# Down projection by one level of Strassen's scheme, with the sums of H on GpSimd

## The edit

The step of the MLP becomes 256 tokens by 256 hidden channels (two blocks, `j` and `j + 6`), so that a batch is two halves of six steps. In each step a quadrant of H is 128 hidden channels by 128 tokens, and a quadrant of w_out is 128 hidden channels by 192 output channels. Seven products of quadrant sums take the place of eight products of quadrants, each again as three f16 matmuls. GpSimd makes the five sums or differences of H that Strassen's scheme needs, ScalarE makes their high parts, VectorE their low parts and those of the two plain quadrants. The seven products have a place each in four banks, two to a bank; the first matmul of a pair of places is 384 columns wide, with zeros for the second place. At the end of each half VectorE combines the seven places into the four quadrants of the output in seven operations (`final`), instead of four for each batch. The combination for the second half of a batch stands at step 1 of the next batch, that for the first half at step 7. The sums of w_out are made before the MLP. The normalised x1 has two buffers instead of four tiles.

```diff
+PROD_ORDER = (M5, M4, M3, M2, M7, M6, M1)
+PLACE = {M5: 0, M4: 1, M3: 2, M2: 3, M7: 4, M6: 5, M1: 6}
+FREED_BY = {M5: 3, M4: 3, M3: 4, M2: 4, M7: 6, M6: 6, M1: 7}
...
+            def sum_h(c):
+                i = c % GBUF
+                pool.wait_ge(gelu_done, 2 * c + 2)
+                if c >= GBUF:
+                    pool.wait_ge(h_lo, 2 * (c - GBUF + 1))
+                h, g = h32[i], hsum[i]
+                pool.tensor_tensor(g[:, M1 - 2], h[:, 0, 0], h[:, 1, 1], ALU.add).then_inc(h_summed, 1)
+                pool.tensor_tensor(g[:, M6 - 2:M7 - 1], h[:, :, 1], h[:, :, 0], ALU.subtract).then_inc(h_summed, 1)
+                pool.tensor_tensor(g[:, M5 - 2:M2 - 1], h[:, 0], h[:, 1], ALU.add).then_inc(h_summed, 1)
...
-            for key in sorted(AT):
-                for i in AT[key]:
-                    work(i)
+            for n in range(NBATCH):
+                for m in range(MT):
+                    for i in AT[n, m, 0]:
+                        work(i)
+                    sum_h(n * MT + m)
+                    for i in AT[n, m, 1]:
+                        work(i)
...
+            def split_sums(c):
+                i = c % HBUF
+                dve.wait_ge(hsum_hi, c + 1)
+                dve.scalar_tensor_tensor(h16[i][:, 1, 2:N_PROD], hsum[c % GBUF], up[:, 2:3], h16[i][:, 0, 2:N_PROD],
+                                         ALU.mult, ALU.subtract).then_inc(h_lo, 1)
...
-            def final(n):
-                p = n % 2
-                for t in range(TPB):
-                    dve.wait_ge(down_done, (n * MT + MT - 1) * TPB + t + 1)
-                    dve.scalar_tensor_tensor(x3[:, p, t], bank[2 + t][:, 0:C], down[:, 1:2], x3[:, p, t],
-                                             ALU.mult, ALU.add).then_inc(out_done, 1)
+            def final(half_batch):
+                n, th = half_batch // 2, half_batch % 2
+                out4 = x3[:, n % 2, 2 * th:2 * th + 2].rearrange("p t (h c) -> p (t h) c", h=2)
+                start, end = (half_batch + 1) * MH * N_PROD - N_PROD, half_batch * N_FINAL
+                same, cross = out4[:, 0:4:3], out4[:, 1:3]
+                plus, minus = down[:, 1:2], down[:, 2:3]
+                for i, (needs, by, part, to) in enumerate((
+                        (4, minus, acc[:, 0:4:3], same), (4, plus, acc[:, 0:2], cross), (4, plus, acc[:, 1:3], same),
+                        (4, plus, acc[:, 2:4], cross), (6, minus, acc[:, 4], out4[:, 0]), (6, plus, acc[:, 5], out4[:, 3]),
+                        (7, plus, acc[:, 6:7].to_broadcast([P, 2, CH]), same))):
+                    dve.wait_ge(down_done, start + needs)
+                    if i >= 2:
+                        dve.wait_ge(out_done, end + (i if i == N_FINAL - 1 else i - 1))
+                    dve.scalar_tensor_tensor(to, part, by, to, ALU.mult, ALU.add).then_inc(out_done, 1)
...
-                    split_h(n, m)
+                    split_h(n * MT + m)
+                    split_sums(n * MT + m)
                     if m == 1 and n >= 1:
-                        final(n - 1)
+                        final(2 * n - 1)
+                    if m == MH + 1:
+                        final(2 * n)
                     for i in AT[n, m, 1]:
                         work(i)
...
+            def sums_high(c):
+                i = c % HBUF
+                act.wait_ge(h_summed, 3 * c + 3)
+                if c >= HBUF:
+                    act.wait_ge(down_done, (c - HBUF + 1) * N_PROD)
+                act.activation(h16[i][:, 0, 2:N_PROD], hsum[c % GBUF], ACT.Copy, scale=up[:, 2:3]).then_inc(hsum_hi, 1)
...
+                    for a in range(2):
+                        if c >= GBUF and a == 0:
+                            act.wait_ge(h_lo, 2 * (c - GBUF) + 1)
+                            act.wait_ge(h_summed, 3 * (c - GBUF + 1))
+                        act.activation(h32[c % GBUF][:, a].rearrange("p t n -> p (t n)"), bank[0][:, a * 2 * P:(a + 1) * 2 * P],
+                                       ACT.Gelu, bias=bin_sb[:, j + a * MH:j + a * MH + 1],
+                                       scale=down[:, 0:1]).then_inc(gelu_done, 1)
                     for half in range(2):
                         for i in AT[n, m, half]:
                             work(i)
                             if i.kind == LO:
                                 o1_high(i.n, i.part)
+                        if half == 0:
+                            sums_high(c)
...
             def mm_down(n, m):
                 c = n * MT + m
-                pe.wait_ge(h_lo, c + 1)
-                for t in range(TPB):
-                    if m == 0 and n >= 1:
-                        pe.wait_ge(out_done, (n - 1) * TPB + t + 1)
+                th, j = m // MH, m % MH
+                half_batch = 2 * n + th
+                pe.wait_ge(h_lo, 2 * c + 2)
+                for o in PROD_ORDER:
+                    if j == 0 and half_batch >= 1:
+                        pe.wait_ge(out_done, (half_batch - 1) * N_FINAL + FREED_BY[o])
+                    opens, at = j == 0 and PLACE[o] % 2 == 0, PLACE[o]
+                    closes = j == MH - 1 and (PLACE[o] % 2 == 1 or o == M1)
                     for part in range(3):
                         s, w = ((0, wout_hi), (0, wout_lo), (1, wout_hi))[part]
-                        mm = pe.matmul(bank[2 + t][:, 0:C], h16[m % HBUF][:, s, t * P:(t + 1) * P], w[:, m],
-                                       start=(m == 0 and part == 0), stop=(m == MT - 1 and part == 2))
+                        dst, moving = acc[:, at], w[:, j, o]
+                        if opens and part == 0 and o != M1:
+                            dst, moving = acc[:, at:at + 2], wout_hi_all[:, o::MH * N_PROD - o]
+                        mm = pe.matmul(dst, h16[c % HBUF][:, s, o], moving, start=opens and part == 0, stop=closes and part == 2)
                     mm.then_inc(down_done, 1)
```

More of the change, by code:

```diff
@@ L35 @@
 HBUF = 3
+GBUF = 2
+MH = MT // 2
+CH = C // 2
+N_PROD = 7
+M3, M4, M1, M6, M7, M5, M2 = range(N_PROD)
+PROD_ORDER = (M5, M4, M3, M2, M7, M6, M1)
+PLACE = {M5: 0, M4: 1, M3: 2, M2: 3, M7: 4, M6: 5, M1: 6}
+FREED_BY = {M5: 3, M4: 3, M3: 4, M2: 4, M7: 6, M6: 6, M1: 7}
+N_FINAL = 7
 W_STEPS = KT * MT // 4
@@ L40 @@
 W_TOP = 512.0
-H_TOP = 16384.0
+H_TOP = 8192.0
 Y_SCALE = 2.0 ** 8
@@ L121, in prologue @@
         if s >= 6:
-            spare += [(WO, i, 0) for i in range((s - 6) * 6, (s - 5) * 6)]
+            spare += [(WO, i, 0) for i in range((s - 6) * 4, (s - 5) * 4)]
         n = len(items)
@@ L132, in prologue @@
     out += [(IH, g - 2, 0), (VS, g - 2, 0), (X3, 0, 0), (LO, g - 1, 2), (IH, g - 2, 1), (VS, g - 2, 1), (LO, g - 1, 3)]
[L133 to L137, removed]
+    out += [(L2, g - 1, 0), (L2, g - 1, 1), (L1, g, 0), (WO, 8, 0), (WO, 9, 0), (L1, g, 1), (LO, g, 0)]
+    out += [(WT, 0, 0), (L2, g - 1, 2), (LO, g, 1), (WT, 1, 0), (L2, g - 1, 3), (WO, 10, 0), (WO, 11, 0), (WO, 12, 0)]
+    out += [(L1, g, 2), (LO, g, 2), (WT, 2, 0), (L1, g, 3), (IH, g - 1, 0), (VS, g - 1, 0), (WO, 13, 0), (WO, 14, 0), (LO, g, 3), (L2, g, 0)]
+    out += [(WT, 3, 0), (IH, g - 1, 1), (VS, g - 1, 1), (L2, g, 1), (VLH, 0, 0), (WO, 15, 0), (WT, 4, 0), (L2, g, 2)]
+    out += [(WO, 16, 0), (WO, 17, 0)] + [(L2, g, 3), (WT, 5, 0), (IH, g, 0), (VS, g, 0), (IH, g, 1), (VS, g, 1)]
     n = PER_IMG + 1
@@ L365, in metaformer @@
         up = sb("up", [P, 3])
-        down = sb("down", [P, 2])
+        down = sb("down", [P, 3])
         inv = sb("inv", [P, 3])
@@ L401, in metaformer @@
         v3 = region_in[:, 2 * x16_size:2 * x16_size + TPB * C].rearrange("p (t c) -> p t c", t=TPB)
[L402 to L405, removed]
+        x3s = region_in[:, 2 * x16_size:2 * x16_size + TPB * C].bitcast(F16).rearrange("p (s t c) -> p s t c", s=2, t=TPB)
+        h32 = [region_out[:, i * NT:(i + 1) * NT].rearrange("p (a t n) -> p a t n", a=2, t=2) for i in range(GBUF)]
+        h32_4 = [region_out[:, i * NT:(i + 1) * NT].rearrange("p (q n) -> p q n", q=4) for i in range(GBUF)]
+        hsum_at = GBUF * NT
+        hsum = [region_out[:, hsum_at + i * g_size:hsum_at + (i + 1) * g_size].rearrange(
+            "p (o n) -> p o n", n=P) for i in range(GBUF)]
+        h16_at = hsum_at + GBUF * g_size
+        h16 = [region_out[:, h16_at + i * op_size:h16_at + (i + 1) * op_size].bitcast(F16).rearrange(
+            "p (s o n) -> p s o n", s=2, n=P) for i in range(HBUF)]
+        x3n_at = h16_at + HBUF * op_size
+        x3n = region_out[:, x3n_at:x3n_at + 2 * C].rearrange("p (t c) -> p t c", t=2)
         stats3 = sb("stats3", [P, TPB, 6])
@@ L409, in metaformer @@
         rstd3 = sb("rstd3", [P, TPB])
-        bank = [ctx.enter_context(nc.psum_tensor(f"bank{i}", [P, 512], F32)) for i in range(8)]
+        banks_0_1 = [ctx.enter_context(nc.psum_tensor(f"bank{i}", [P, 512], F32)) for i in range(2)]
+        acc_banks = ctx.enter_context(nc.psum_tensor("acc_banks", [P, 4, 512], F32))
+        acc = acc_banks[:, :, :].rearrange("p b (h c) -> p (b h) c", h=2)[:, :, 0:CH]
```

(83 more changed lines are left out.)

68 lines of the change are left out of this document (42 added, 26 removed).

## The computation

```python
x = x + L0_conv(ln_c(x))     # rfft2, two block-diagonal complex layers with GELU, softshrink, irfft2
t = to_tokens(x)             # 16384 tokens x 384
h = gelu(ln_t(t) @ in_weight.T + in_bias, approximate=False)    # 16384 x 1536
t = t + h @ out_weight       # 1536 x 384
```

## Baseline

| what | value |
|---|---|
| time, median of 3 runs | 2107.54 us (2105.37 to 2108.66) |
| profiled execution: its own time / span | 2110.6 us / 2108.8 us |
| TensorE matmuls busy | 1998.4 us, 95% of the span |
| VectorE busy | 1187.8 us, 56% |
| ScalarE busy | 855.7 us, 41% |
| GpSimd busy | 166.7 us, 8% |
| chain that ended last, by engine | PE 84%, DMA 4%, SyncE's queue 3%, DVE 3%, ACT 2% |
| of it the up projection, line 1307 | 33% of the span |
| of it the down projection, line 1319 | 33% |
| granted TensorE clock after 400 us | 0.99 to 1.00 of full speed |
| statistics of x1, 128x384 (VectorE, line 889) | 545 ns for each tile |
| their aggregation (VectorE, line 894) | 155 ns for each tile |
| reciprocal root on GpSimd (lines 681, 683, 685) | 212, 1008 and 198 ns for each batch |
| high part of x1, 128x384 (ScalarE, line 1084) | 511 ns for each tile |

### One profiled run, no edit

How to read it: one execution, slowest core, us unless ns; L and a number is a source line. 1 busy time by engine, 2 the same in 40 slices (tenths; PEclk the granted TensorE clock), 3 DMA queues, 4 the chain that set the end, 5 groups by cost and what they waited for, 6 DMA issues and landing times.

```text
span 2108.8 us, 34482 instructions
## 1 busy us (share of the span) xinstructions
PE 1998.4 (95%) x13732; PEld 1114.9 (53%) x13732; DVE 1187.8 (56%) x2370; ACT 855.7 (41%) x1417; POOL 166.7 (8%) x293
## 2 busy tenths in 40 slices
PE   3685999999999999999999999999999999999999
PEld 1564445555555446556555456555555545555554
DVE  7577675556556675455566555555445444545543
ACT  6566554444443444344455334344344222222221
POOL 2235120000000120000011000000000000000000
PEclk8798999999999999999999999999999999999999
DMA  8766363433334563243443344332333222222320
GB/s 270 207 192 182 123 202 98 121 97 95 100 100 114 165 181 85 91 128 110 112 140 121 105 120 124 87 94 84 104 98 91 61 60 61 60 60 60 72 64 31
DMA packets 236428, 235.66 MB, mean 112 GB/s; under 512 B 118232, under 2 KB 227946, under 8 KB 236268
## 3 DMA queue, kind: packets, MB, share of 16 engines
q1 hardware_dynamic: 234644, 233.43, 38.8%
q10 hardware_dynamic: 1624, 0.03, 0.0%
HBM read 106.79 MB, written 75.50 MB: 86 GB/s over the span
## 4 chain that ended last, share of the span: by engine, by line
PE 84%; DMA 4%; SPq 3%; DVE 3%; ACT 2%; issue 2%; POOL 1%; DVEq 0%; ACTq 0%; POOLq 0%
PE bank L1307 33%; PE bank L1319 33%; PE bank L1155 9%; PE bank L1219 4%; PE bank L1145 4%; DMA l1in<-gf 2%; SPq L538 2%; DMA region_in<-x3s 1%; SPq L610 1%; DVE stats L744 1%; ACT stage_x L990 1%; ACT x3s L1084 0%; SPq L528 0%; DVE y L793 0%; POOL rstd L671 0%
## 5 line engine op out<-in xcount | busy, mean ns | idle before, releaser
L1319 PE MATMUL bank<-wout_hi,region_out 128*128 128x384 f16 x3072 | 813.7, 327 | 1.8 <-DVE x L926 1.8
L1307 PE MATMUL bank<-region_in,win_hi 128*128 128x512 f16 x2304 | 688.4, 380 | 21.0 <-DMA region_in<-x3s 19.2
L1129 ACT ACTIVATE region_out<-bank,bin_sb,down 128x512 f32<-128x512 f32 x384 | 298.1, 776 | 763.1 <-PE bank L1307 761.8
L1319 PE MATMUL bank<-wout_lo,region_out 128*128 128x384 f16 x1536 | 500.9, 326 | 0.0
L1319 PEld LDWEIGHTS bank<-wout_hi,region_out 128*128 128x128 f16 x3072 | 300.2, 98 | 269.6 <-issue 73.0
L1307 PE MATMUL bank<-region_in,win_lo 128*128 128x512 f16 x1152 | 438.0, 380 | 0.0
L917 DVE TENSOR_SCALAR region_out<-region_out,up 128x512 f16<-128x512 f32 x384 | 183.8, 479 | 297.9 <-ACT region_out L1129 297.8
L1307 PEld LDWEIGHTS bank<-region_in,win_hi 128*128 128x128 f16 x2304 | 217.2, 98 | 245.5 <-issue 30.0
L919 DVE SCALAR_TENSOR_TENSOR region_out<-region_out,up 128x512 f16<-128x512 f32 x384 | 288.5, 751 | 13.7
L1319 PEld LDWEIGHTS bank<-wout_lo,region_out 128*128 128x128 f16 x1536 | 150.6, 98 | 90.0 <-issue 0.3
L1307 PEld LDWEIGHTS bank<-region_in,win_lo 128*128 128x128 f16 x1152 | 112.8, 98 | 136.9 <-issue 1.4
(11 more groups left out here) (92 smaller groups left out, 1537.0 us busy)
## 6 DMA issues: line engine op xcount, KB each, us to landing
x<-x_dram SPq DMA_DIRECT2D x34, 768.0 KB, 4.8
spectrum_w<-y SPq DMA_DIRECT2D x32, 768.0 KB, 5.3
cols<-spectrum_w SPq DMA_DIRECT2D x64, 384.0 KB, 4.5
l1in<-gf SPq DMA_DIRECT2D x256, 96.0 KB, 2.6
inverse_h<-y SPq DMA_DIRECT2D x62, 384.0 KB
region_in<-inverse_h SPq DMA_DIRECT2D x62, 384.0 KB
out_dram<-x SPq DMA_DIRECT2D x31, 768.0 KB, 3.6
stage_x<-x_dram SPq DMA_DIRECT2D x29, 768.0 KB, 5.8
```

What stands on the lines that cost most here:

```text
L1129: act.activation(h32[m % HBUF], bank[0][:, 0:NT], ACT.Gelu, bias=bin_sb[:, m:m + 1], scale=down[:, 0:1]).then_inc(gelu_done, 1)
L1307: mm = pe.matmul(bank[0][:, 0:NT].rearrange("p (t n) -> p t n", t=TPB), w[:, k, hid], xa[:, s, :, k], start=(i == 0), stop=(i == last))
L1319: mm = pe.matmul(bank[2 + t][:, 0:C], h16[m % HBUF][:, s, t * P:(t + 1) * P], w[:, m], start=(m == 0 and part == 0), stop=(m == MT - 1 and ...
```

## Expected

The prediction took TensorE to bound the MLP stage. It set 305 us lost in new waits (about 150, 120 and 35) against 78 gained, and predicted 2310 us, range 2190 to 2430.

## Timing with the edit

New time over old: 1.1841, so slower.

The kernel takes 2494.83 us (2489.88 to 2499.79, 4 runs) against 2106.93 us (2105.37 to 2108.66, 4 runs) before: a ratio of 1.1841, 95% interval 1.1813 to 1.1868. It is slower by 388 us, and outside the predicted range of 2190 to 2430 us. The profiled execution has a span of 2490.9 us, 382.1 us more than before.

The account below looks back on a forecast made before the run.

Parts of the forecast that it names:

- The main cause: MLP loop: GpSimd's sums lie between the GELU and ScalarE's copy, which precedes the next GELU; added waits outweigh TensorE's gain.
- TensorE's gain of 78 us: Down projection: step falls from 1.95 to 1.7 us, about 93 us over 384 steps, less 15 for openings.
- double-width openings: Down projection: three per half, over 64 halves, give back 15 us of TensorE's gain.
- The combination behind the split of the sums, 150 us: VectorE, each half: banks come free too late for TensorE; 2 to 3 us of stall on 64 halves.
- forecast 10.6: Combination of a half: banks come free about 10.6 us after that step began; TensorE wants the last after 7 to 9.
- GpSimd's wait for the statistics: Step 7: statistics come behind the combination, GpSimd waits ahead of the next sums; 3 to 5 us per batch, about 120 us.
- the split of the next input: Split of the next input, priced together with the loop at some 35 us.
- the loop of GELU, sums and copy: MLP step: GELU near 1.0, sums some 1.9, copy near 0.75 us; loop about 3.85 us against TensorE's 3.65.

## Review

### Why the prediction had the direction right and the size too small

The prediction said slower, 2310 us, from a gain of 78 us on TensorE and 305 us of new waits. These terms add up to 2334 us, not 2310: 227 us slower. It came out at 2494.83 us, slower by 388 us.

**The main cause stands.** TensorE's work did get shorter, and the kernel lost because each step now leads through GpSimd: GELU, GpSimd's sums (475, 767 and 863 ns), ScalarE's copy (827 ns), VectorE's low part (883 ns), with ScalarE and VectorE standing at those sums in program order. With the sums made but read by nobody the kernel took 2293.13 us, 202 us less; without the sums altogether 2226.52 us. So GpSimd's sums account for 268 of the 388 us: about 202 as waits in a row and 67 by running beside the other engines, where VectorE's splits were 15 to 43% slower.

**TensorE's gain of 78 us: right in kind, a quarter of it too much.** 192-column products take slots of 0.0825 us, with their weight loads hidden, as forecast from the 96-column products. But a step without waits went from 3.89 to 3.70 us, 0.19 us rather than 0.25: the 21 products take 1.73 us rather than 1.7, and 18 up matmuls of 256 columns 1.97 us where 9 of 512 took 1.94 (from the first start to that of the next product). That is 73 us over 384 steps, less 15 for the double-width openings: 58. The Trainium skill (TensorE: Matmul & The Clock Gate, section "Back-to-back issue gap") gives N / 2.4 + 2.5 ns at the higher clock for an isolated matmul of N columns, and about 131 ns for one of 512 columns in a stream in which each has its weight load. An estimate from the first is 1.94 us for 9 of 512 and 1.97 for 18 of 256, and 1.95 against 1.73 for the two forms of the down projection, 0.19 us per step. The trace agrees with the first and not with the second: each matmul here has its weight load, and 9 of 512 columns took 1.94 us, 216 ns each.

**The combination behind the split of the sums, 150 us: right in size, and only in part for the reason given.** Steps 2 and 8, in which a new half opens its banks, are 142 us longer over 30 batches. In one late batch the last combining operation ended 11.2 us after step 1 began (forecast 10.6), and TensorE stood still for 3.44 us. With the combination put ahead of the split the kernel took 2380.97 us, 114 us less, and TensorE's wait for it fell from 111.8 to 26.5 us. But 48 of the 142 us also go when nobody reads GpSimd's sums, as the split ahead of the combination then does not wait for them.

**GpSimd's wait for the statistics, and the split of the next input, 155 us with the loop: near in size for the steps named, with some luck.** Steps 9 to 11, behind the statistics, are 128 us longer. But 120 us of the term were put down to GpSimd's wait, and with the reciprocal root behind the next sums the kernel took 2437.06 us, only 58 us less.

**The step that failed: the loop of GELU, sums and copy was called "just over a bare TensorE step", and so priced at next to nothing (35 us together with the split of the next input).** Its length came out near the forecast, 3.90 us from one sum to the next in late batches against 3.85, though in part by luck: the parts that the prediction names add up to 3.65 us, and GpSimd's sums took 2.1 us and not 1.9, which 640 elements at 2 to 2.6 ns do not give either (1.3 to 1.7 us). What was wrong is its price. By the prediction's own figures a step that goes at 3.85 us and not at 3.65 loses 0.2 us, nearly all that TensorE gains in it; where the loop sets the pace a step takes 3.90 us, against 3.89 before. And it was held against the plain step alone. In steps with side work ScalarE and VectorE have other work in the same queues, which now stands behind a sum; the Fourier part's waits for its own inputs grew too (for `l1in` from 19.5 to 53.0 us), as did the up projection's for the GELU (1.7 to 80.4 us). The seven steps in which TensorE stands neither at the combination nor behind the statistics should have been some 40 us shorter over batches 1 to 30 (0.19 us each); they were 59 us longer. With the sums made but read by nobody they were 4 us shorter, without the sums 8 us.

**Three terms were not in the sum.** The MLP starts 22 us later: until the sums of w_out begin, at about 146 us, the kernel is some 2 us ahead of the one before, and when they end the Fourier part is 20 us behind. VectorE's splits slow down while GpSimd works, 67 us on the path. And TensorE's granted clock, 0.981 before, is 0.934, in part because long waits are followed by work at half clock (the last section shows one); this last is spread over the steps counted above. None of the three shows in the forecast. Of the 161 us between the prediction's terms and the result, some 99 lie in those seven steps (59 longer instead of 40 shorter) and 22 in the later start.

**What is not settled.** The 118 us that the kernel without sums keeps above the kernel before were read from its steps (the later start 24, steps 2 and 8 61, steps 9 to 11 32); that the last two come from the combination and the two-buffer split of x1 is not shown by a run. And the order alone does not give the loss back: with all work kept and the sums used one step later the kernel took 2341.42 us, with the combination ahead of the split and the reciprocal root behind the next sums on top 2422.17 us, because VectorE then held back the operand of the next product (235.1 us of waits). The amount of VectorE's work, 1668 us busy instead of 1188, was on the path in every order run here.

### What to carry to other kernels

A saving on the engine that bounds a kernel is worth having only if the operands of the shorter work cost no new stage in its loop: here 0.19 us of TensorE per step was paid for with some 3.8 us of GpSimd, ScalarE and VectorE in a row. Price a new stage against the fullest steps of the schedule and against every piece of work that stands behind it in the same queue, not against the plain step. And before moving a wait forward in a queue, look at who waits for the work that it overtakes.

### What the runs showed of the hardware

**VectorE and GpSimd slow each other on SBUF operands.** With GpSimd's sums running beside them, VectorE's 128x256 low part of the plain quadrants took 656 ns instead of 484 and the 128x256 high part 493 instead of 344, while the combination, with one input in PSUM, took 607 and 610. GpSimd's 128x128 sum took 0.46 us in most steps of a late batch, also beside VectorE's high part, and 0.86 us at 2301.70 us, where it began while VectorE's 0.88 us low part of the sums was running. The Trainium skill (SBUF — State Buffer, section "Who interferes with whom") says that a VectorE instruction with two SBUF inputs, or in a mode that uses two ports, contends with GpSimd, and one with at most one SBUF input otherwise does not. The trace agrees for the low part (two SBUF inputs, slower) and for the combination (one, not slower). The high part has one SBUF input and is slower too; by that section of the Trainium skill this needs a two-port mode, and which mode it ran in no run here shows.

**A long wait costs TensorE twice.** In the kernel after, TensorE stood still for 7.85 us ahead of a down projection, and the 21 matmuls behind it, but for the last, ran at half clock. TensorE's timeline, and then the stretches around it (engines' busy us, granted clock, DMA share, GB/s):

```profile
863.15 0.48 PE L1424 MATMUL acc_banks<-wout_hi,region_out 128*128 128x384 f16 x1 [7.85 <-DVE x L996]
863.43 0.36 PE L1424 MATMUL acc_banks<-wout_lo,region_out 128*128 128x192 f16 x1
863.59 0.52 PE L1424 MATMUL acc_banks<-wout_hi,region_out 128*128 128x192 f16 x2
...
866.87 0.38 PE L1405 MATMUL bank<-region_in,win_hi 128*128 128x256 f16 x2
```

```profile
core 0: us, PE busy (x) PEld busy (x) DVE busy (x) ACT busy (x) POOL busy (x), PEclk, DMA share, GB/s
...
850.00:860.00 10.00, 5.30 (x54) 4.00 (x51) 4.85 (x13) 3.08 (x7) 3.65 (x7) 1.00 0.26 79
860.00:870.00 10.00, 6.85 (x51) 5.15 (x52) 5.79 (x11) 5.50 (x10) 1.83 (x3) 0.66 0.45 160
```

The slots of 192 columns are 0.16 us apart there (863.43 to 863.59) instead of 0.0825, the 1.2 GHz level instead of 2.4, and the step's down projection takes 3.72 us (863.15 to 866.87) instead of 2.07 (2319.35 to 2321.42). That one followed a wait of 3.44 us, at a granted clock of 1.00. Over the MLP the up projections that took longer than the median of 2.13 us (first start to last end) exceed it by 47 us in sum; before, by 4 us over a median of 2.11.
